# The low halves of the FFN's inner values: one VectorE instruction per pair of tiles in place of two POOL instructions

## Chip, cores and metric

One core of a Trainium2 chip. The metric is the device time of one launch in microseconds (us). TensorE is called PE below (its weight loads PEld), VectorE DVE, ScalarE ACT, GpSimd POOL, SyncE SP.

## What is computed

For 8 sequences of 256 tokens with 512 features, in float32, three blocks, each followed by a layer norm:

```python
x = layernorm(x + mixer(x))        # rms norm, 8-bit linears, convolution, scans, silu
x = layernorm(x + wkv(x, ctx))     # exponentially weighted average over time
x = layernorm(x + ffn(x))
# the ffn
h = gelu(x @ ternary(W1).T + b1)   # 512 -> 2048
y = h @ ternary(W2).T + b2         # 2048 -> 512
y = round(y / scale) * scale       # one scale for the whole tensor, from max |y|
```

## The kernel before

One sequence is one step of the outer loop. A body b works on several sequences at once, so that the engines overlap: the recurrence (prefix products and sums) of sequence b+1, the convolution of b+2, the mixer's output and the wkv average of b, and the FFN of b-1. Bodies 1 and 2 are written out, 3 to 5 are a hardware loop, 6 to 9 are written out again; steps of a sequence outside 0 to 7 fall away, so body 6 has no convolution and no quantisation of x, and bodies 7 and 8 have little more than the FFN. What comes out of the FFN goes to DRAM, and a last stage (from about 1150 us on) rounds and normalises it.

Each engine runs its own list of steps, in an order written out by hand in its `body`. The engines meet at counting semaphores: a step waits for a value, and whatever stands behind it on its engine waits with it.

The FFN of a sequence goes over 16 tiles of inner values in 8 pairs q. For each pair PE computes the tile products (`hidden`, line L1468, into `hid`); ACT applies gelu (L749) into `h` (float32) and writes the fp16 high half `hh` of the scaled value (L757); POOL computes the fp16 low half `hl`: it scales `h` in place (L505) and subtracts `hh` (L507), both 128x512. PE then multiplies both halves with W2 (`output`, L1478), two pairs behind `hidden`. Buffers hold two pairs, so:

- the gelu of pair q waits until `hl` of pair q-2 is there, and its L757 until PE has used pair q-2 (`h_used`);
- `output` of pair q waits for `hl` of pair q;
- `ffn_out` (DVE L1180) reads the sum after pair 7.

PE's order in a full body is: pairs 0, 1, 2, 3 of the FFN between other products, then `x_transposed` and `projected` of b+2, `mixer_out`, pairs 4 to 7, `conv_scales`, the last two `output`, `keys`. ACT's order puts `alpha` (L695, L696; it reads what DVE's `dt_a`, L1044, writes) between gelu 0 and gelu 1, and `sum_abs` (L708) between gelu 2 and gelu 3.

Other names of DVE lines used below: L983 and L987 `conv`, L1030 and L1036 `product_out` (L1030 reads PSUM), L1055 `inverse_prefix`, L1061 and L1064 `running_sum`, L950 to L965 `x_quantised`, L972 `projected`, L1120, L1110 and L1113 `mixer_out`, L1070 to L1078 `prefix`, L993 to L1002 `conv_scales`, L1130 `mixer_norm`, L1172 `x2_low`. On POOL: L490 `dt_b`, L527 `residual`, L496 and L499 `state`, L532 and L534 the small steps for an inverse square root, that of `mixer_norm` among them.

Of the kernel before, what the change touches and what calls it, by code (L numbers as in the profile page):

```python
# [1 line left out]

# [8 lines left out]
ALU = mybir.AluOpType  # L28
# [46 lines left out]
def wait(eng, signal, b, k=None):  # L75

    v = signal.value(b, k)
    if isinstance(v, int) and v <= 0:
        return
    eng.wait_ge(signal.sem, v)  # L80


def wait_apart(eng, held, signal, b, k=None):


    wait(eng, signal, b, k)
    eng.sem_inc(held.sem, 1)


def build(nc, x, ctxt, win, wdt, wx, wout, w1, w2, pack, rows, out, x2_dram, y_dram):  # L90
    with ExitStack() as ctx:
# [6 lines left out]
        def sig(name, per=1):  # L98
            return Signal(ctx.enter_context(nc.semaphore(name)), per)
# [25 lines left out]
        area, o = {}, 0  # L125
# [26 lines left out]
        h = tiles(area["h"], 4)  # L152
# [97 lines left out]
        hi_done, lo_done = sig("hi_done", 2), sig("lo_done", 2)  # L250
        hid_full, gelu_done = sig("hid_full", KH), sig("gelu_done", KH)
        NQ = KH // 2
        hh_done, hs2_done, hl_done, h_used = sig("hh_done", NQ), sig("hs2_done", NQ), sig("hl_done", NQ), sig("h_used", NQ - 1)
        y_done, y_out, ymx_done, ym_done = sig("y_done", 2), sig("y_out", 32), sig("ymx_done", 2), sig("ym_done")


# [170 lines left out]
        def _(pool):  # L427
# [70 lines left out]
                wait(pool, tc_done, b, half + 1)  # L498
                g.tensor_tensor(cy[:, s], cy[:, s], u[:, s], ALU.mult).then_inc(yy_done.sem, 1)  # L499

            def hidden_low(b, q):

                wait_apart(pool, pool_held, hh_done, b, q + 1)
                o = slice(2 * (q % 2), 2 * (q % 2) + 2)
                g.tensor_scalar(h[:, o], h[:, o], hscale, 0.0, ALU.mult, ALU.add).then_inc(hs2_done.sem, 1)  # L505
                wait(pool, hs2_done, b, q + 1)
                g.tensor_tensor(hl[:, o], h[:, o], hh[:, o], ALU.subtract).then_inc(hl_done.sem, 1)  # L507

            def values(b):

                wait(pool, ek_done, b)
# [59 lines left out]
            def body(b):  # L571
                at(average, b - 1)
                at(mixed_rsqrt, b - 1)
                at(x_scaled, b + 2)
                at(dt_b, b + 1, 0)
                at(hidden_low, b - 1, 0)
                at(dt_b, b + 1, 1)
                at(residual, b)
                at(hidden_low, b - 1, 1)
                at(hidden_low, b - 1, 2)  # L580
                at(hidden_low, b - 1, 3)
                at(conv, b + 2, 0)
                at(conv, b + 2, 1)
                at(hidden_low, b - 1, 4)
                at(hidden_low, b - 1, 5)
                at(hidden_low, b - 1, 6)
                at(hidden_low, b - 1, 7)
                at(mixer_rsqrt, b)
                at(state, b + 1, 0)
                at(values, b)  # L590
                at(state, b + 1, 1)
# [249 lines left out]
        def _(dve):  # L841
# [325 lines left out]
            def x2_low(b):  # L1167

                for i in range(2):
# [2 lines left out]
                    t.scalar_tensor_tensor(lo[:, s], pair[i][:].rearrange("p (c t) -> p c t", c=2), X_SCALE, hi[:, s],  # L1172
                                           ALU.mult, ALU.subtract).then_inc(lo_done.sem, 1)

            def ffn_out(b):
                for i in range(TT):
                    wait(dve, pair_full[i], b, 4)
# [86 lines left out]
            def body(b):  # L1264
# [7 lines left out]
                at(product_out, b + 1, B_OUT, 1)  # L1272
                at(dt_a, b + 1, 0)
                at(dt_a, b + 1, 1)
                at(product_out, b + 1, C_OUT, 0)
                at(inverse_prefix, b + 1, 0)
                at(inverse_prefix, b + 1, 1)
                at(product_out, b + 1, C_OUT, 1)
                at(running_sum, b + 1, 0)
                at(x_quantised, b + 2)  # L1280
                at(running_sum, b + 1, 1)
                at(projected, b + 2)
                at(mixer_out, b)
                at(conv, b + 2, 0)
                at(conv, b + 2, 1)
                at(prefix, b + 1, 0)
                at(conv_scales, b + 2)
                at(prefix, b + 1, 1)
                at(mixer_norm, b)
                at(ffn_out, b - 1)  # L1290
                at(conv_quantised, b + 2)
# [307 lines left out]
```

## Time and profile before

| | |
|---|---|
| median of 3 runs | 1218.9 us (1218.64 to 1219.69) |
| span of the profiled execution | 1219.2 us, first to last instruction |
| DVE busy | 1003.0 us, 82% |
| PE busy | 614.6 us, 50% |
| ACT busy | 520.4 us, 43% |
| POOL busy | 514.9 us, 42% |
| granted PE clock, mean | 0.749 |

The profiled execution has no time of its own in the list of runs; its span stands in for it and is 0.3 us above their median. The chain of work that ended last is 55% DVE, 18% PE, 15% issue, 7% POOL. From 365 us to 946 us five full bodies run, one each 116 us or so, and DVE is busy for some 109 us of each.

### The profile page before, as it was taken

The numbers are of one execution on the slowest core, as the hardware profiler recorded it, in microseconds if no ns is written. First come the engines' busy times: TensorE is split into PE (matmuls) and PEld (weight loads), VectorE is DVE, ScalarE is ACT, GpSimd is POOL, SyncE is SP. The second block draws the span as 40 slices with busy tenths as digits, with TensorE's granted clock in tenths as the row PEclk, the third lists the DMA queues.
The fourth block names the chain that finished last, engine by engine and source line by source line (L and its number), as shares of the span: only waits on it lengthen the run. The fifth ranks groups of instructions, "written<-read, shape, count | busy, mean of one in ns | idle before, by whom it ended". The sixth has DMA issues, their size and how long they took to land.

```text
span 1219.2 us, 11703 instructions
## 1 busy us (share of the span) xinstructions
PE 614.6 (50%) x3834; PEld 426.5 (35%) x3834; DVE 1003.0 (82%) x1381; ACT 520.4 (43%) x708; POOL 514.9 (42%) x399
## 2 busy tenths in 40 slices
PE   0310531213615873677467557765774586292900
PEld 0100421112404651454255336434542463261600
DVE  2869888969999989998999899899989997725054
ACT  6250523134126453555256345436543544352533
POOL 2544247143244465346435633553554336342411
PEclk9855775566857886798678868877887789596955
DMA  9403211001000200010020001000100010014026
GB/s 365 170 0 138 87 70 69 0 1 52 1 0 1 70 1 17 28 43 1 17 70 1 0 19 69 0 0 17 52 0 17 0 52 1 34 36 169 4 77 216
DMA packets 18397, 59.84 MB, mean 49 GB/s; under 512 B 1713, under 2 KB 1713, under 8 KB 15281
## 3 DMA queue, kind: packets, MB, share of 16 engines
q1 hardware_dynamic: 18352, 59.29, 13.2%
q8 instruction: 23, 0.38, 0.1%
q14 instruction: 22, 0.17, 0.0%
HBM read 46.70 MB, written 12.58 MB: 49 GB/s over the span
## 4 chain that ended last, share of the span: by engine, by line
DVE 55%; PE 18%; issue 15%; POOL 7%; ACT 3%; DMA 1%; DVEq 0%; SPq 0%; POOLq 0%; ACTq 0%
DVE work L983 5%; PE big L1364 5%; DVE work L1030 4%; PE pair L1478 4%; DVE work L1055 4%; PE hid L1468 3%; DVE work L1138 3%; DVE work L1036 3%; POOL work L453 2%; DVE work L1044 2%; DVE work L1014 2%; PE two L1427 2%; DVE work L1064 2%; DVE work L1082 2%; DVE work L897 2%
## 5 line engine op out<-in xcount | busy, mean ns | idle before, releaser
L1364 PE MATMUL big<-work,w_dt 128*128 128x256 bf16 x512 | 94.6, 371 | 128.7 <-DVE work L1014 93.4
L505 POOL TENSOR_SCALAR work<-work,sc 128x512 f32<-128x512 f32 x64 | 63.2, 988 | 205.0 <-ACT work L757 204.8
L1364 PE MATMUL big<-work,w_x 128*128 128x256 bf16 x1024 | 131.6, 293 | 14.0 <-issue 10.5
L1478 PE MATMUL pair<-w_late,work 128*128 128x512 f16 x512 | 125.2, 391 | 3.7 <-POOL work L507 3.7
L1468 PE MATMUL hid<-work,w_late 128*128 128x256 f16 x1024 | 123.3, 274 | 5.9 <-ACT work L749 2.8
L1364 PEld LDWEIGHTS big<-work,w_dt 128*128 128x128 fp8e4 x512 | 66.6, 132 | 158.6 <-issue 134.6
L1364 PEld LDWEIGHTS big<-work,w_x 128*128 128x128 fp8e4 x1024 | 107.3, 106 | 35.6 <-issue 16.5
L1468 PEld LDWEIGHTS hid<-work,w_late 128*128 128x128 f16 x1024 | 100.1, 98 | 28.9 <-ACT work L749 4.5
L749 ACT ACTIVATE work<-hid,pk,sc 128x256 f32<-128x256 f32 x128 | 70.3, 563 | 60.1 <-PE hid L1468 57.1
L983 DVE SCALAR_TENSOR_TENSOR work<-work,pk 128x256 f32<-128x256 f32 x128 | 81.0, 700 | 0.8 <-POOL work L483 0.8
L507 POOL TENSOR_TENSOR work<-work 128x512 f16<-128x512 f32 x64 | 79.2, 1237 | 5.3
L453 POOL TENSOR_SCALAR work<-work,sc 128x2048 f32<-128x2048 f32 x19 | 55.7, 2940 | 44.7 <-issue 25.9
L1478 PEld LDWEIGHTS pair<-w_late,work 128*128 128x128 f16 x512 | 51.4, 101 | 63.8 <-issue 13.2
L757 ACT ACTIVATE work<-work,sc 128x512 f16<-128x512 f32 x64 | 46.2, 722 | 51.4 <-PE pair L1478 49.9
L1030 DVE TENSOR_TENSOR work<-big,work 128x512 f32<-128x512 f32 x96 | 61.6, 678 | 6.2 <-PE big L1364 5.5
L1036 DVE TENSOR_SCALAR work<-work 128x1024 f32<-128x1024 f32 x48 | 60.8, 1266 | 1.7
L708 ACT ACTIVATE work<-work 128x1024 f32<-128x1024 f32 x16 | 16.9, 1057 | 105.0 <-DVE work L1064 105.0
L1364 PE MATMUL big<-work,w_in 128*128 128x256 bf16 x256 | 42.7, 342 | 30.5 <-DVE work L1030 24.7
L721 ACT ACTIVATE work<-pair,sc 128x256 f32<-128x256 f32 x32 | 12.8, 474 | 103.7 <-PE pair L1436 103.7
L496 POOL TENSOR_TENSOR work<-work 128x1024 f32<-128x1024 f32 x16 | 40.1, 2505 | 40.2 <-DVE work L1078 40.2
L477 POOL TENSOR_SCALAR work<-work,pk 128x256 f32<-128x256 f32 x64 | 41.3, 658 | 35.4 <-DVE work L972 35.3
L1055 DVE TENSOR_TENSOR_SCAN work<-work,cst 128x256 f32<-128x256 f32 x64 | 53.2, 899 | 0.0
(195 smaller groups left out, 1625.2 us busy)
## 6 DMA issues: line engine op xcount, KB each, us to landing
work<-x SPq DMA_DIRECT2D x16, 512.0 KB, 5.7
work<-w SPq DMA_DIRECT2D x8, 1024.0 KB, 4.8
work<-wx SPq DMA_DIRECT2D x7, 1024.0 KB, 23.7
w_late<-wdt SPq DMA_DIRECT2D x4, 1024.0 KB, 14.1
work<-ctxt SPq DMA_DIRECT2D x8, 512.0 KB, 4.0
x_dram<-work SPq DMA_DIRECT2D x8, 512.0 KB, 3.0
y_dram<-work SPq DMA_DIRECT2D x16, 256.0 KB, 2.0
work<-x_dram SPq DMA_DIRECT2D x8, 512.0 KB, 5.9
```

Source lines behind the costliest of these rows:

```text
L453: g.tensor_scalar(dst, src, inv[name], ROUND, ALU.mult, ALU.add).then_inc(magic_done.sem, 1)
L505: g.tensor_scalar(h[:, o], h[:, o], hscale, 0.0, ALU.mult, ALU.add).then_inc(hs2_done.sem, 1)
L507: g.tensor_tensor(hl[:, o], h[:, o], hh[:, o], ALU.subtract).then_inc(hl_done.sem, 1)
L749: s.activation(h[:, m % 4], hid[i][:], ACT.Gelu, bias=pcol("b1", m), scale=a1_scale).then_inc(gelu_done.sem, 1)
L757: s.activation(hh[:, o:o + 2], h[:, o:o + 2], ACT.Identity, scale=hscale).then_inc(hh_done.sem, 1)
L983: t.scalar_tensor_tensor(xc[:, m], xp[:, m, k:k + T], pcol("cw", TAPS * m + k), xc[:, m], ALU.mult, ALU.add).then_inc(taps_done.sem, 1)
L1030: t.tensor_tensor(dst[:, 2 * k:2 * k + 2], big[use % NB][:], rows_of(area[r], 2), ALU.mult)\
L1036: t.tensor_scalar(s, s, high, low, ALU.min, ALU.max).then_inc((zc_done, bc_done, cc_done)[n].sem, 1)
L1055: t.tensor_tensor_scan(r, r, capb, initial=1.0 / SHIFT, op0=ALU.mult, op1=ALU.min).then_inc(rp_done.sem, 1)
L1364: last = t.matmul(big[use % NB][:, j], w[:, k, n0 + j * P:n0 + (j + 1) * P], rhs[:, k], start=(k == 0), stop=(k == kn - 1))
L1468: last = t.matmul(hid[i][:], w1v[:, k, m * P:(m + 1) * P], part_[:, k], start=(k == 0 and n == 0), stop=(k == KD - 1 and n == 1))
L1478: last = t.matmul(pair[i][:], part_[:, o, i * P:(i + 1) * P], w2v[:, m], start=(m == 0 and n == 0), stop=(m == KH - 1 and n == 1))
```

## The change

The step `hidden_low(b, q)` leaves POOL's list and enters DVE's. It is one `scalar_tensor_tensor` there: `hl = h * hscale - hh`, with the same operands and the same result; `h` is no longer scaled in place, and the semaphore between the two POOL instructions goes. Nothing changes on PE, ACT and SP. (In the changed file all lines stand 17 or more lower; `hidden_low` is L1145 there.)

```diff
-            def hidden_low(b, q):
-
-                wait_apart(pool, pool_held, hh_done, b, q + 1)
-                o = slice(2 * (q % 2), 2 * (q % 2) + 2)
-                g.tensor_scalar(h[:, o], h[:, o], hscale, 0.0, ALU.mult, ALU.add).then_inc(hs2_done.sem, 1)
-                wait(pool, hs2_done, b, q + 1)
-                g.tensor_tensor(hl[:, o], h[:, o], hh[:, o], ALU.subtract).then_inc(hl_done.sem, 1)
...
+            def hidden_low(b, q):
+                wait(dve, hh_done, b, q + 1)
+                o = slice(2 * (q % 2), 2 * (q % 2) + 2)
+                t.scalar_tensor_tensor(hl[:, o], h[:, o], hscale, hh[:, o], ALU.mult, ALU.subtract).then_inc(hl_done.sem, 1)
...
                 at(dt_a, b + 1, 1)
+                at(hidden_low, b - 1, 0)
                 at(product_out, b + 1, C_OUT, 0)
                 at(inverse_prefix, b + 1, 0)
+                at(hidden_low, b - 1, 1)
                 at(inverse_prefix, b + 1, 1)
                 at(product_out, b + 1, C_OUT, 1)
                 at(running_sum, b + 1, 0)
+                at(hidden_low, b - 1, 2)
                 at(x_quantised, b + 2)
+                at(hidden_low, b - 1, 3)
                 at(running_sum, b + 1, 1)
                 at(projected, b + 2)
                 at(mixer_out, b)
+                at(hidden_low, b - 1, 4)
                 at(conv, b + 2, 0)
+                at(hidden_low, b - 1, 5)
                 at(conv, b + 2, 1)
                 at(prefix, b + 1, 0)
+                at(hidden_low, b - 1, 6)
                 at(conv_scales, b + 2)
                 at(prefix, b + 1, 1)
+                at(hidden_low, b - 1, 7)
                 at(mixer_norm, b)
                 at(ffn_out, b - 1)
```

POOL's list before, in body 2, from the second step for the inverse square root of x to the convolution (`dt_b` is L490, `residual` L527, `hidden_low` L505 and L507):

```order
L468 TENSOR_TENSOR sm<-sm,cst 128x2 [waits rst_v]
L490 TENSOR_TENSOR work<-work 128x1024 [waits bc_done,dt_done]
L505 TENSOR_SCALAR work<-work,sc 128x512 [waits hh_done]
L507 TENSOR_TENSOR work<-work 128x512 [waits hs2_done]
L490 TENSOR_TENSOR work<-work 128x1024 [waits bc_done,dt_done]
L527 TENSOR_SCALAR work<-work 128x1024 [waits xr_in]
```

The same place with the change (`dt_b` is L473 there, `residual` L502, the convolution L460):

```order
L451 TENSOR_TENSOR sm<-sm,cst 128x2 [waits rst_v]
L473 TENSOR_TENSOR work<-work 128x1024 [waits bc_done,dt_done] x2
L502 TENSOR_SCALAR work<-work 128x1024 [waits xr_in]
L460 TENSOR_SCALAR work<-work,pk 128x256 [waits big_read,xq_done]
```

The second L490 and L527 no longer stand behind a wait for `hh_done`.

DVE's list before, in body 2, from `mixer_out` (L1120, L1110, L1113) to the convolution's first half (L983, L987):

```order
L1120 SCALAR_TENSOR_TENSOR work<-two,sm,work 128x512 [waits two_full]
L1110 BN_STATS sm<-work 128x6 [waits out_read] x2
L1113 BN_AGGR sm<-sm 128x2 [waits st1_done] x2
L983 SCALAR_TENSOR_TENSOR work<-work,pk 128x256 [waits tap1_done] x4
L983 SCALAR_TENSOR_TENSOR work<-work,pk 128x256 [waits taps_done] x4
L987 TENSOR_REDUCE work<-work 128x256 [waits taps_done]
```

The same place with the change (L1087, L1077, L1080, then `hidden_low` L1145, then the convolution L950, L954):

```order
L1087 SCALAR_TENSOR_TENSOR work<-two,sm,work 128x512 [waits two_full]
L1077 BN_STATS sm<-work 128x6 [waits out_read] x2
L1080 BN_AGGR sm<-sm 128x2 [waits st1_done] x2
L1145 SCALAR_TENSOR_TENSOR work<-work,sc 128x512 [waits hh_done]
L950 SCALAR_TENSOR_TENSOR work<-work,pk 128x256 [waits tap1_done] x4
L950 SCALAR_TENSOR_TENSOR work<-work,pk 128x256 [waits taps_done] x4
L954 TENSOR_REDUCE work<-work 128x256 [waits taps_done]
L1145 SCALAR_TENSOR_TENSOR work<-work,sc 128x512 [waits hh_done]
```

The convolution now stands behind a wait of DVE for pair 4's `hh_done`, and pair 5 comes between its halves.

## Rows read from the trace of the kernel before

**Rows 1.** Table by stretches: length, then PE, PEld, DVE, ACT, POOL busy.
```profile
714.00:830.00 116.00, 75.19 (x478) 52.45 (x478) 108.70 (x151) 55.87 (x74) 54.51 (x44) 0.79 0.06 23
...
782.50:791.20 8.70, 7.85 (x51) 4.87 (x48) 4.34 (x8) 4.55 (x9) 7.12 (x10) 0.93 0.00 0
```
**Rows 2.** Groups by form: busy us, mean ns, then idle before and releaser.
```profile
L507 POOL TENSOR_TENSOR work<-work 128x512 f16<-128x512 f32 x64 | 79.2, 1237 | 5.3
L505 POOL TENSOR_SCALAR work<-work,sc 128x512 f32<-128x512 f32 x64 | 63.2, 988 | 205.0 <-ACT work L757 204.8
...
L1172 DVE SCALAR_TENSOR_TENSOR work<-pair,work 128x512 f16<-128x512 f32 x16 | 11.1, 692 | 10.8 <-ACT work L737 10.6
```
**Rows 3.** Timeline of DVE (start, us, line, count): groups of one kind.
```profile
347.03 3.25 DVE L983 SCALAR_TENSOR_TENSOR work<-work,pk 128x256 f32<-128x256 f32 x8
...
754.70 0.69 DVE L1036 TENSOR_SCALAR work<-work 128x1024 f32<-128x1024 f32 x1
...
762.17 6.87 DVE L1055 TENSOR_TENSOR_SCAN work<-work,cst 128x256 f32<-128x256 f32 x8
...
770.26 1.07 DVE L1036 TENSOR_SCALAR work<-work 128x1024 f32<-128x1024 f32 x1
...
772.50 2.44 DVE L1064 TENSOR_TENSOR_SCAN work<-cst,work 128x256 f32<-128x256 f32 x4
...
778.92 3.72 DVE L1064 TENSOR_TENSOR_SCAN work<-cst,work 128x256 f32<-128x256 f32 x4
...
792.63 4.82 DVE L983 SCALAR_TENSOR_TENSOR work<-work,pk 128x256 f32<-128x256 f32 x8
...
799.34 5.19 DVE L983 SCALAR_TENSOR_TENSOR work<-work,pk 128x256 f32<-128x256 f32 x8
...
806.42 1.31 DVE L1070 TENSOR_SCALAR work<-work 128x1024 f32<-128x1024 f32 x1
...
993.57 4.76 DVE L1055 TENSOR_TENSOR_SCAN work<-work,cst 128x256 f32<-128x256 f32 x8
```
**Rows 4.** Timeline of POOL and of DVE in body 4, around L490.
```profile
759.34 2.36 POOL L490 TENSOR_TENSOR work<-work 128x1024 f32<-128x1024 f32 x1
761.66 1.49 POOL L527 TENSOR_SCALAR work<-work 128x1024 f32<-128x1024 f32 x1
...
759.51 2.75 DVE L1036 TENSOR_SCALAR work<-work 128x1024 f32<-128x1024 f32 x1
```
**Rows 5.** Timeline of DVE in body 6, `dt_a`.
```profile
985.00 6.72 DVE L1044 TENSOR_SCALAR work<-work,sc 128x256 f32<-128x256 f32 x8
```
**Rows 6.** Timeline of ACT in body 4: first `alpha`, L757 of pair 1.
```profile
758.30 1.06 ACT L695 ACTIVATE work<-work 128x1024 f32<-128x1024 f32 x1
...
764.65 0.72 ACT L757 ACTIVATE work<-work,sc 128x512 f16<-128x512 f32 x1
```
**Rows 7.** Timeline in body 4: end of `mixer_out` on DVE, L757 of pair 4.
```profile
792.28 0.42 DVE L1113 BATCH_NORM_AGGREGATE sm<-sm 128x2 f32<-128x6 f32 x2
...
793.89 0.72 ACT L757 ACTIVATE work<-work,sc 128x512 f16<-128x512 f32 x1 [1.16 <-PE pair L1478]
```
**Rows 8.** Timeline of DVE in body 4, `ffn_out`.
```profile
823.00 1.51 DVE L1180 SCALAR_TENSOR_TENSOR work<-pair,sc,b_b 128x512 f32<-128x512 f32 x2 [0.79 <-PE pair L1478]
```
**Rows 9.** Timeline of ACT and DVE in body 6.
```profile
1005.54 1.06 ACT L708 ACTIVATE work<-work 128x1024 f32<-128x1024 f32 x1 [3.72 <-DVE work L1064]
...
1007.54 0.72 ACT L757 ACTIVATE work<-work,sc 128x512 f16<-128x512 f32 x1
...
1020.05 0.72 ACT L757 ACTIVATE work<-work,sc 128x512 f16<-128x512 f32 x1 [1.22 <-PE pair L1478]
...
1030.95 5.03 DVE L1130 TENSOR_SCALAR work<-work,sm 128x512 f32<-128x512 f32 x2 [4.29 <-PE pair L1478]
```
**Rows 10.** Timeline in body 7: L757 and L507 of pair 7.
```profile
1097.48 0.72 ACT L757 ACTIVATE work<-work,sc 128x512 f16<-128x512 f32 x1 [1.22 <-PE pair L1478]
...
1099.18 1.15 POOL L507 TENSOR_TENSOR work<-work 128x512 f16<-128x512 f32 x1
```

More of the change, by code:

```diff
@@ L252, in build @@
         NQ = KH // 2
-        hh_done, hs2_done, hl_done, h_used = sig("hh_done", NQ), sig("hs2_done", NQ), sig("hl_done", NQ), sig("h_used", NQ - 1)
+        hh_done, hl_done, h_used = sig("hh_done", NQ), sig("hl_done", NQ), sig("h_used", NQ - 1)
         y_done, y_out, ymx_done, ym_done = sig("y_done", 2), sig("y_out", 32), sig("ymx_done", 2), sig("ym_done")
@@ L575, in body @@
                 at(dt_b, b + 1, 0)
-                at(hidden_low, b - 1, 0)
                 at(dt_b, b + 1, 1)
                 at(residual, b)
-                at(hidden_low, b - 1, 1)
-                at(hidden_low, b - 1, 2)
-                at(hidden_low, b - 1, 3)
                 at(conv, b + 2, 0)
                 at(conv, b + 2, 1)
[L584 to L587, printed above, removed]
                 at(mixer_rsqrt, b)
```

## The prediction

> **What bounds the kernel now.** I read the page first, then the table by stretches, then the groups by form, then the timeline of one body, engine by engine. In body 4 DVE is busy for 108.7 of 116 us, PE for 75.2, POOL for 54.5 [rows 1], so whatever lengthens or shortens DVE's list there comes through to the end nearly whole. What DVE does not use is mostly one stretch, where it takes PE's results of `projected` and `mixer_out` as they come: from 782.5 to 791.2 it is busy for 4.34 of 8.70 us [rows 1].
>
> The second thing to see is that DVE's busy time is not all work. The same eight L983 take 3.25 us where POOL is idle and 4.82 and 5.19 us in body 4 [rows 3]; four L1064 take 2.44 and 3.72; eight L1055 take 4.76 and 6.87. Each long one lies over a POOL instruction. When L490 starts at 759.34, the L1036 that follows it at 759.51 takes 2.75 us, to the end of L490 and its own 0.69 more [rows 3, 4]. So the two engines take turns at something, for a whole instruction each, and POOL's L505 and L507 cost DVE time although POOL is itself far from being the bound.
>
> **Removed: DVE's stalls behind L505 and L507.** In body 4, by the groups against their quiet twins: L983 1.57 and 1.94; L1064 1.28; L1055 2.11, of which about 0.9 belongs to L527, which ends at 763.15, so 1.2; L1036 1.07 and L1070 1.31, where a quiet L1036 of the same kind and size takes 0.69, so 0.4 and 0.6 [rows 3, 4]. Sum 7.0 us a body. That is the gain, and it is less than half of what the two instructions occupy: 8 times (0.99 + 1.24) = 17.8 us of POOL [rows 2]. The rest ran while DVE read PSUM or waited.
>
> **Added: eight instructions.** A 128x512 `scalar_tensor_tensor` with fp16 output is there as L1172, 0.69 us [rows 2]. It reads one operand from PSUM and the new one reads both from SBUF; a quiet L983 of half the size takes 3.25 / 8 = 0.41 us [rows 3], so the price lies between 0.41 and 0.82, and I take L1172's. 8 x 0.69 = 5.5 us a body. Were this all, a body would win 1.5 us.
>
> **Moved: L490 and L527 start earlier.** Without `hidden_low` in front, the second `dt_b` (L490) is released by the end of L1036 at 755.4 and not at 759.34, and `residual` (L527) follows at once. Both now fall on `dt_a`'s eight L1044. Body 6 shows such a meeting: eight L1044 take 6.72 us there [rows 5]. Before, the pair cost L1036 2.1 and L1055 0.9, together 3.0, of 2.36 us for L490 and 1.49 for L527, whose last 1.1 or so is its own work [rows 4]: the first 0.3 of L490 ran beside L1030. Now nothing runs free, 3.4 to 3.5. Cost 0.5 us. Worse, half of `dt_a` ends 2 us later, and ACT's `alpha` waits for it. From `alpha`'s start to the end of pair 1's L757 ACT needs 765.37 - 758.30 = 7.07 us [rows 6]. With `alpha` at 760.3, pair 1 is there at about 767.4, and DVE, having done pair 0, `product_out` (2.0) and half of L1055 (2.4), comes to it at about 766.5. DVE waits: 0.8 us.
>
> **Added: waits of DVE for ACT.** For each pair I set DVE's arrival against the end of L757. Pair 0: there before. Pair 2: there long before. Pair 3: `sum_abs` and gelu 3 end 2.8 us after the first `running_sum`; pair 2 and `x_quantised` fill 3.5. No wait. Pair 4: it is the large one. Its L757 waits for PE to use pair 2, and PE takes pair 2 up only after `mixer_out` and `hidden` 4. DVE ends `mixer_out` at 792.70, L757 ends at 794.61 [rows 7], and a semaphore lies between: 2.0 us in which DVE stands. Queued behind the waiting instruction are both halves of the convolution and `prefix`, and for these wait PE's `conv_scales` and POOL's `state`, so nothing fills the hole. Pairs 5, 6, 7: the convolution (5 us) and `prefix` (4.4 us) lie between, ACT is ahead. `hl` of pairs 4 to 7 comes later than before, but pair 7 is the only one that PE then needs soon: it stands behind `prefix`, and `output` 7 starts 0.7 us later than DVE's list would else allow. Before `ffn_out` DVE idles 0.79 us [rows 8], which covers it.
>
> **Sum of a full body.** -7.0 + 5.5 + 0.5 + 0.8 + 2.0 = +1.8. Two small ones against each other: relief in the second `running_sum` (1.3, less 0.7 for pair 3) ends where DVE waits for PE anyway and is lost, +0.6; pair 7 is covered, -0.7. So +1.7 a body, and five bodies (1 to 5) give +8.5.
>
> **Body 6.** It has no `x_quantised` and no convolution to lie between the pairs. Entry as above, +0.5 (L1044 was already long); pair 1's wait 1.1; pair 3: DVE arrives 0.7 us after the first `running_sum` and L757 ends 2.7 us after `sum_abs` starts (1005.54 to 1008.26) [rows 9], a wait of 2.2; relief there 1.7, four instructions 2.8 of which one is in the entry. That makes some +3.7 at `mixer_out`. Then pair 4 waits 2.0 and pair 5, straight behind it, 2.8 more (PE paces a pair at 3.47 us, so L757 of pair 5 ends at 1020.77 [rows 9]). Against this stand 2.7 of relief in `prefix`, the 4.29 idle and about 4 of stall at L1130 [rows 9]; L496 and L499 fall on `prefix` in its place and cost about 4.7. Net from `mixer_out` to `ffn_out` about +1.5. Body 6: +5.
>
> **Bodies 7 and 8.** DVE is nearly free, and `hl` is ready sooner. For pair 7 it was ready at 1100.33, 2.13 us after L757 ended [rows 10]; now 0.1 + 0.69. That is 1.35 a body, and 0.6 more in body 7, where `mixer_norm` no longer waits for POOL's small steps behind L507: -3.3 together. Before pair 7 PE sets the pace and nothing is gained.
>
> **Total.** 8.5 + 5 - 3.3 = +10.2 on the span of 1219.2, 1229.4; less the 0.3 by which the span lies above the median, 1229 us.
>
> **A rule against this change.** The Trainium skill, "Perfetto Trace Analysis", section "Optimizing Scalar/DVE Operations", says that where DVE is saturated some of its work may be given to ACT or even GpSimd, and that between GpSimd and DVE this might not help, since they share an SBUF read port. The change goes the other way. By the first half of that rule alone the 44 us of rival 4 would be lost; the trace bears out the second half, since L983 takes 5.19 us beside POOL and 3.25 alone [rows 3], and by it the 7.0 and the 5.5 stand against each other as above.
>
> **Rivals.**
>
> (1) *Relief wins; faster.* The waits for ACT do not add to the path: L490 and L527 slip in where DVE reads PSUM, so that neither the 0.5 nor the 0.8 arises, and the 2.0 us at pair 4 come out of the 4.4 us that DVE idles just ahead of it, because with the relief before them PE's `projected` and `mixer_out` run earlier. Then a body gives 5.5 - 7.0 = -1.5, bodies 1 to 6 give -9, the tail -3.3: 1206.6. It decides from the point where the waits and the moved stalls come to less than 1.5 a body. For it: the relief can be read from the rows, while the waits are worked out. Against it: PE's order ties pair 4 to `mixer_out`, since `output` 2 stands behind it, and an earlier `mixer_out` moves DVE's arrival as much as pair 4. Chance 0.17.
>
> (2) *The waits and moved stalls are half as long.* About 0 a body and +2 in body 6, less 3.3: 1218. Chance 0.13.
>
> (3) *The stall moves into the new instruction; much slower.* The new instruction reads two operands from SBUF. If it loses a turn to L496 once in a body (pair 6 stands directly in front of it) it costs up to 2.3 us, by L490, of the same size [rows 4]: 6 x 2.3 = 14 on top, 1243. The Trainium skill, "SBUF — State Buffer", section "Who interferes with whom", says that a DVE instruction with two SBUF inputs contends with a GpSimd instruction that reads SBUF, and that the later one blocks fully. Against it: L496 is released by the instruction in front of pair 6 and needs a semaphore, so DVE should be first. Chance 0.07.
>
> (4) *Only the load counts.* The stalls behind L505 and L507 are taken over by POOL's other work, which slides into the same places: 64 x 0.69 = 44 less the tail, about 1259. Against it: the other POOL steps are released by DVE and ACT, not by `hidden_low`, except L490 and L527. Chance 0.03.
>
> My forecast, 1222 to 1237: 0.60.
>
> **Range and chances.** About 0.2% is what a measurement of this kernel can tell from no change, so the same means 1216.5 to 1221.3. Unknown costs around 1229: the price of the instruction (0.41 to 0.82 by 64 gives -18 to +8, though the size of L1172 makes the low end unlikely), pair 4 (1.5 to 2.5), body 6 (2 to 8). I leave out half of rival 1 and rivals 3 and 4: 1211 to 1240. Slower 0.69, same 0.13, faster 0.18.
>
> **What the changed profile would show.** DVE busy up by little or down (5.5 against 7.0 a body); POOL busy at about 375; L983 in groups of eight at 3.25; a new group L1145 of 64 at about 0.69 with idle time in front of it of some 25 to 30 us, released by ACT's L757, most of it at pair 4; L1044 stretched to about 6 in each body as in body 6. An L1145 of over 1 us on average would speak for rival 3; L983 still at 5 us for rival 4; idle in front of L1145 under 10 us for rival 1, and the forecast would be wrong.

## The result

| | before | change |
|---|---|---|
| median | 1219.3 us (1218.64 to 1220.82) | 1226.55 us (1225.12 to 1227.02) |
| ratio | | 1.006, 95% interval 1.0045 to 1.0074 |
| span of the profiled execution | 1219.2 us | 1224.8 us |
| DVE busy | 1003.0 us | 1003.9 us |
| POOL busy | 514.9 us | 371.5 us |

The change is slower by 0.6%, inside the forecast range and 2.5 us below the forecast of 1229. The profiled execution of the change has a time of its own, 1226.59 us, 1.8 us above its span.

**DVE's groups.** From the page of the changed kernel, line, engine, operation, tiles, count, then busy us, mean ns, and idle time before them with what ended it:

```profile
PE 619.4 (51%) x3826; PEld 428.1 (35%) x3834; DVE 1003.9 (82%) x1445; ACT 521.6 (43%) x708; POOL 371.5 (30%) x271
...
L1145 DVE SCALAR_TENSOR_TENSOR work<-work,sc 128x512 f16<-128x512 f32 x64 | 47.8, 746 | 62.1 <-ACT work L724 62.1
...
L950 DVE SCALAR_TENSOR_TENSOR work<-work,pk 128x256 f32<-128x256 f32 x128 | 63.3, 565 | 0.8 <-POOL work L466 0.8
```

The groups by form of the kernel before, for `conv`, `product_out`, `inverse_prefix`, `running_sum` and `dt_a`:

```profile
L983 DVE SCALAR_TENSOR_TENSOR work<-work,pk 128x256 f32<-128x256 f32 x128 | 81.0, 700 | 0.8 <-POOL work L483 0.8
...
L1036 DVE TENSOR_SCALAR work<-work 128x1024 f32<-128x1024 f32 x48 | 60.8, 1266 | 1.7
L1055 DVE TENSOR_TENSOR_SCAN work<-work,cst 128x256 f32<-128x256 f32 x64 | 53.2, 899 | 0.0
L1064 DVE TENSOR_TENSOR_SCAN work<-cst,work 128x256 f32<-128x256 f32 x64 | 48.1, 812 | 0.5
...
L1044 DVE TENSOR_SCALAR work<-work,sc 128x256 f32<-128x256 f32 x64 | 32.5, 578 | 0.0
```

With the change (L950, L1003, L1022, L1031, L1011 in the same order) they take 63.3, 52.4, 43.3, 39.0 and 40.0 us. So 45 us of DVE time are given back in four groups, 7.5 are lost in one, smaller groups give some 9, and 47.8 are spent on L1145: DVE is as busy as before. What is new is in front of L1145: DVE idles 62.1 us there. Some 22 of these lie in bodies 1 to 6, the other 40 in the last two, where DVE has little else to do.

**Where the time goes, body by body.** The first scan of `wkv` in a body (L1138 before, L1105 with the change) is a good mark. Body 4 begins and ends, on DVE's timeline of the kernel before, here:

```profile
716.53 3.99 DVE L1138 TENSOR_TENSOR_SCAN work<-sc,work 128x256 f32<-128x256 f32 x3
...
832.54 3.99 DVE L1138 TENSOR_TENSOR_SCAN work<-sc,work 128x256 f32<-128x256 f32 x3
```

and with the change here:

```profile
719.30 2.83 DVE L1105 TENSOR_TENSOR_SCAN work<-sc,work 128x256 f32<-128x256 f32 x1
...
835.49 3.41 DVE L1105 TENSOR_TENSOR_SCAN work<-sc,work 128x256 f32<-128x256 f32 x2
```

| from mark to mark, us | before | change | |
|---|---|---|---|
| start to body 1's mark | 371.81 | 371.03 | -0.8 |
| body 1 | 112.96 | 115.41 | +2.4 |
| bodies 2 to 5 | 463.83 | 465.17 | +1.3 |
| body 6 | 94.11 | 99.32 | +5.2 |
| body 7 and all behind it | 176.5 | 173.9 | -2.6 |

Bodies 2 to 5 lose 0.3 us each; body 6 loses most of what there is to lose, body 1 2.4 us (more on that below), and the tail gives 2.6 back.

**Body 4 in rows.** Timeline of DVE and POOL (start, us) with the change:

```profile
758.07 5.42 DVE L1011 TENSOR_SCALAR work<-work,sc 128x256 f32<-128x256 f32 x8
758.31 2.38 POOL L473 TENSOR_TENSOR work<-work 128x1024 f32<-128x1024 f32 x1 [10.44 <-DVE work L1003]
760.66 1.08 POOL L502 TENSOR_SCALAR work<-work 128x1024 f32<-128x1024 f32 x1
...
769.34 0.75 DVE L1145 SCALAR_TENSOR_TENSOR work<-work,sc 128x512 f16<-128x512 f32 x1 [0.91 <-ACT work L724]
...
797.77 0.75 DVE L1145 SCALAR_TENSOR_TENSOR work<-work,sc 128x512 f16<-128x512 f32 x1 [1.95 <-ACT work L724]
...
798.44 3.25 DVE L950 SCALAR_TENSOR_TENSOR work<-work,pk 128x256 f32<-128x256 f32 x8
...
825.85 1.61 DVE L1152 SCALAR_TENSOR_TENSOR work<-pair,sc,b_b 128x512 f32<-128x512 f32 x2 [0.21 <-PE pair L1458]
```

The list of DVE in body 4, added up in both traces, each instruction from its start to the next one's, less idle time, gives against before: `conv` -3.5, `product_out` -2.4, `inverse_prefix` -2.0, `running_sum` -1.2, `prefix` -0.6, `dt_a` +2.45, small ones 0: **-7.3**. L1145: **+5.3**. Idle before L1145: **+2.9**, before other lines **-0.6**. Sum +0.2, which is what the marks say. The mean of bodies 1 to 5, reckoned in the same way, is -7.6, +5.3, +2.9 and +0.2, in all +0.8, a fifth of the marks' +3.8. So body 4 stands for the others in all but the last term.

### The profile page after: what moved, and what is told of

The parts are those of the page before. It is cut to its first block, busy times and chain, and to the rows that moved or that the text cites. A ratio compares the mean times of both kernels' runs of the same rounds, so it can differ in the third digit from the quotient of the medians.

```text
span 1224.8 us, 11567 instructions
## 1 busy us (share of the span) xinstructions
PE 619.4 (51%) x3826; PEld 428.1 (35%) x3834; DVE 1003.9 (82%) x1445; ACT 521.6 (43%) x708; POOL 371.5 (30%) x271
## 4 chain that ended last, share of the span: by engine, by line
DVE 52%; issue 19%; PE 15%; POOL 6%; ACT 6%; DMA 1%; DVEq 0%; SPq 0%; POOLq 0%; ACTq 0%
DVE work L997 4%; PE big L1344 4%; PE pair L1458 3%; DVE work L950 3%; DVE work L1105 3%; DVE work L1041 3%; DVE work L1011 2%; POOL work L436 2%; PE hid L1448 2%; DVE work L981 2%; PE two L1407 2%; DVE work L1003 2%; DVE work L1049 2%; DVE work L864 2%; DVE work L1022 2%
## 5 line engine op out<-in xcount | busy, mean ns | idle before, releaser
L1344 PE MATMUL big<-work,w_x 128*128 128x256 bf16 x1024 | 135.0, 297 | 20.1 <-DVE work L997 11.2
L1458 PE MATMUL pair<-w_late,work 128*128 128x512 f16 x512 | 128.2, 398 | 7.5 <-DVE work L1145 7.3
L1145 DVE SCALAR_TENSOR_TENSOR work<-work,sc 128x512 f16<-128x512 f32 x64 | 47.8, 746 | 62.1 <-ACT work L724 62.1
L460 POOL TENSOR_SCALAR work<-work,pk 128x256 f32<-128x256 f32 x64 | 41.3, 658 | 149.2 <-DVE work L939 149.1
L479 POOL TENSOR_TENSOR work<-work 128x1024 f32<-128x1024 f32 x16 | 42.7, 2671 | 119.4 <-DVE work L1045 119.4
L724 ACT ACTIVATE work<-work,sc 128x512 f16<-128x512 f32 x64 | 46.2, 722 | 51.8 <-PE pair L1458 50.4
L950 DVE SCALAR_TENSOR_TENSOR work<-work,pk 128x256 f32<-128x256 f32 x128 | 63.3, 565 | 0.8 <-POOL work L466 0.8
L473 POOL TENSOR_TENSOR work<-work 128x1024 f32<-128x1024 f32 x16 | 38.0, 2372 | 77.7 <-DVE work L1003 77.7
L1003 DVE TENSOR_SCALAR work<-work 128x1024 f32<-128x1024 f32 x48 | 52.4, 1091 | 1.7
L1041 DVE TENSOR_TENSOR_SCAN work<-work 128x256 f32<-128x256 f32 x64 | 45.6, 774 | 0.6
```

The costliest lines, as they stand in the source:

```text
L479: g.tensor_tensor(u[:, s], u[:, s], al[:, s], ALU.mult).then_inc(hs_done.sem, 1)
L724: s.activation(hh[:, o:o + 2], h[:, o:o + 2], ACT.Identity, scale=hscale).then_inc(hh_done.sem, 1)
L950: t.scalar_tensor_tensor(xc[:, m], xp[:, m, k:k + T], pcol("cw", TAPS * m + k), xc[:, m], ALU.mult, ALU.add).then_inc(taps_done.sem, 1)
L1003: t.tensor_scalar(s, s, high, low, ALU.min, ALU.max).then_inc((zc_done, bc_done, cc_done)[n].sem, 1)
L1041: t.tensor_tensor_scan(al[:, m], al[:, m], fl[:, m], initial=SHIFT, op0=ALU.mult, op1=ALU.mult)\
L1145: t.scalar_tensor_tensor(hl[:, o], h[:, o], hscale, hh[:, o], ALU.mult, ALU.subtract).then_inc(hl_done.sem, 1)
```

## Experiments

Times of the runs below are beside the kernel before on the same chip: 1220.5 us for nolow, poolorder, late4 and late, 1220.3 us for the others. The change stands with its own interval, beside 1219.3 us. A period is the mean of bodies 2 to 5, mark to mark.

| | median us | ratio, 95% | period | body 6 |
|---|---|---|---|---|
| before | | | 116.0 | 94.1 |
| change | 1226.55 | 1.0045 to 1.0074 | 116.3 | 99.3 |
| nolow | 1176.39 | 0.961 to 0.9656 | 109.4 | 83.1 |
| poolreads | 1277.88 | 1.045 to 1.0485 | 123.4 | 110.5 |
| poolwrites | 1229.84 | 1.0057 to 1.009 | 116.1 | 98.8 |
| twice | 1250.18 | 1.0225 to 1.0259 | 120.7 | 102.7 |
| poolorder | 1223.43 | 1.0011 to 1.0039 | 115.9 | 94.1 |
| late4 | 1219.7 | 0.9986 to 1.0008 | 114.9 | 100.5 |
| pairone | 1224.59 | 1.0022 to 1.0048 | 116.1 | 99.9 |
| six | 1215.33 | 0.9946 to 0.9974 | 116.0 | 90.8 |
| late | 1202.73 | 0.9835 to 0.9874 | 113.7 | 90.0 |
| late45 | 1202.25 | 0.9834 to 0.9875 | 113.8 | 89.9 |

The two sides of the exchange come first (what DVE gains, what it pays), then the waits, then the order.

### nolow: neither engine computes the low halves

From the changed kernel; `hl` is zeroed once and never written, so PE's products of the low half multiply zeros and their part is missing from the output. PE, ACT's gelu and `ffn_out` wait for `hh_done` where they waited for `hl_done`. The main lines:

```diff
+                link(t.memset(area["hl"], 0.0))
...
-                t.scalar_tensor_tensor(hl[:, o], h[:, o], hscale, hh[:, o], ALU.mult, ALU.subtract).then_inc(hl_done.sem, 1)
...
-                wait(pe, hl_done, b, q + 1)
+                wait(pe, hh_done, b, q + 1)
```

> The low halves are computed by no engine: hl is set to zero once, and everyone who waited for it waits for the high half. Against the kernel before (1219) this removes both POOL instructions. Theory A: the 7.0 us of VectorE stalls a full body go, less what is lost where VectorE waits for PE, and 3 to 4 us in body 6 and some 3 in the tail: 1178 to 1186. Rival B (POOL's instructions cost VectorE nothing, other POOL work takes their place): 1214 to 1217, the tail alone.

It gave 1176.39 us, below the 1178 to 1186 expected. Against before, DVE's list of body 4 is 7.15 us shorter and its idle time 0.46 longer. So two POOL instructions for each of eight pairs cost DVE 7 us in a body while DVE computes none of them: the forecast's 7.0. (L490 and L527 start earlier here too, as in the change; that is about 0.2 of the 7.15, see the part on the moved pair below.) Body 6 fell by 11.0 us, where 3 to 4 were expected. By the periods the low halves cost 116.0 - 109.4 = 6.6 us a body before and 116.3 - 109.4 = 6.9 with the change. So in bodies 2 to 5 6.6 are exchanged for 6.9.

### poolreads and poolwrites: what POOL does while it runs

Both keep the change on DVE and let POOL work at its old places in its list, on an area that nobody uses.

```diff
+            def spin(b, q):
+                wait(pool, hh_done, b, q + 1)
...
+                g.tensor_scalar(scr, norm_b[:], hscale, 0.0, ALU.mult, ALU.add).then_inc(scr_done.sem, 1)
...
+                g.tensor_tensor(scr, scr, b2_b[:], ALU.subtract).then_inc(scr_done.sem, 1)
```

That is poolreads; poolwrites has three of these instead:

```diff
+                g.memset(scr, 0.0).then_inc(scr_done.sem, 1)
```

> The change, with POOL executing its two instructions of before (scale and subtract, 128x512, float32) at the same places of its order again, on an idle area whose result nobody uses. DVE keeps the low halves. Theory A, what the change gains is that DVE no longer stands still beside POOL's two instructions: the stalls come back, 6.5 us per full body (what leaving out the low halves altogether took off the period of the kernel before), so 116.2 to 122.7 us, 6 bodies: 1226.5 + 39 = 1265 us, 1250 to 1270. Theory B, POOL's instructions cost DVE nothing and the change's gain comes from elsewhere (such as the earlier hand-over of hl): 1225 to 1230 us.

> As the run before, but POOL's work in these places is three memsets of 128x512 float32, which read nothing from SBUF and only write it. Theory A, any running POOL instruction stops DVE: stalls as large as in the run before for the same POOL time, 1245 to 1270 us. Theory B (the Trainium skill, SBUF - State Buffer, section Who interferes with whom: a DVE instruction with two SBUF inputs contends only with a GpSimd operation that reads SBUF): the convolution's instructions (L950) keep their 565 ns, only single-input forms get longer, 1226 to 1236 us.

Poolreads gave 1277.88 us, above the 1250 to 1270 expected: body 4 lost 6.7 us against the change, nearly the 6.5 reckoned (7.1 on the mean of bodies 2 to 5), but body 6 lost 11.2 and what is behind it 7.2. Poolwrites gave 1229.84, in the range of theory B, although POOL was busy 107 us more than in the change. DVE's and POOL's timeline of poolreads, at `dt_a` (L1028, POOL idle but for the end), at `inverse_prefix` (L1039) and at the convolution (L967 is the change's L950):

```profile
778.83 2.67 DVE L1028 TENSOR_SCALAR work<-work,sc 128x256 f32<-128x256 f32 x8
...
784.47 5.38 DVE L1039 TENSOR_TENSOR_SCAN work<-work,cst 128x256 f32<-128x256 f32 x4
...
822.09 1.06 POOL L489 TENSOR_SCALAR work<-norm_b,sc 128x512 f32<-128x512 f32 x1 [1.45 <-ACT work L741]
822.50 6.07 DVE L967 SCALAR_TENSOR_TENSOR work<-work,pk 128x256 f32<-128x256 f32 x8
823.23 1.32 POOL L491 TENSOR_TENSOR work<-work,b_b 128x512 f32<-128x512 f32 x1
825.56 0.94 POOL L489 TENSOR_SCALAR work<-norm_b,sc 128x512 f32<-128x512 f32 x1 [1.01 <-ACT work L741]
826.58 1.31 POOL L491 TENSOR_TENSOR work<-work,b_b 128x512 f32<-128x512 f32 x1
...
830.46 1.16 DVE L1162 SCALAR_TENSOR_TENSOR work<-work,sc 128x512 f16<-128x512 f32 x1
```

and poolwrites, first a `product_out` of one input (L1021), then the convolution (L968):

```profile
772.61 0.80 DVE L1021 TENSOR_SCALAR work<-work 128x1024 f32<-128x1024 f32 x1
773.02 0.86 POOL L492 MEMSET work<- 128x512 f32 x1 [0.15 <-POOL work L492]
...
797.70 0.53 POOL L489 MEMSET work<- 128x512 f32 x1 [1.70 <-ACT work L742]
798.17 3.25 DVE L968 SCALAR_TENSOR_TENSOR work<-work,pk 128x256 f32<-128x256 f32 x8
798.38 0.53 POOL L492 MEMSET work<- 128x512 f32 x1 [0.15 <-POOL work L489]
799.06 0.53 POOL L492 MEMSET work<- 128x512 f32 x1 [0.15 <-POOL work L492]
...
801.17 0.53 POOL L489 MEMSET work<- 128x512 f32 x1 [1.59 <-ACT work L742]
```

Eight convolution instructions take 6.07 us beside four POOL instructions that read, and 3.25, the quiet time, beside four that only write. (The memsets are shorter and cover 1.4 us of the 3.25, where the reading instructions cover 4.2 of the 6.07; but over the whole trace 55 L968 that meet only memsets take 476 ns on average, as the 56 that meet nothing.) Four L1039 take 5.38 where 2.43 is quiet. The new instruction is no exception: 1.16 us beside a reading POOL, 0.74 otherwise. For a DVE instruction with two SBUF inputs it is POOL's reading that counts. The Trainium skill, "SBUF — State Buffer", section "Who interferes with whom", says just that of a DVE instruction with two SBUF inputs; the trace agrees. For `tensor_scalar`, which has one tensor input, it is not reading alone: in poolwrites sixteen L1029 (`dt_a`) that meet only memsets take 601 ns on average where 405 is quiet, the L1021 above takes 0.80 where 0.69 is quiet, and its memset 0.86 instead of 0.53. These losses are small because a memset is short: at most 0.4 us for one instruction. How such an instruction fares beside a long POOL instruction that only writes, no run here shows.

### twice: a second new instruction behind each

```diff
                 t.scalar_tensor_tensor(hl[:, o], h[:, o], hscale, hh[:, o], ALU.mult, ALU.subtract).then_inc(hl_done.sem, 1)
...
+                t.scalar_tensor_tensor(scr, norm_b[:], hscale, b2_b[:], ALU.mult, ALU.subtract).then_inc(scr_done.sem, 1)
```

> The change, with a second VectorE instruction of the same form and size (128x512, two SBUF inputs, fp16 to an idle area) behind each of the 64 low halves. It measures what one such instruction costs by itself. Theory A, DVE's list is the bound in the bodies and the low half's step of 0.66 us in the change's trace is its price: 8 x 0.66 = 5.3 us more per full body (period 116.2 to 121.5 us), 5.3 in body 6, and up to 10.6 in the two last bodies, where the waits before the low halves (some 40 us) can hide them: 1226.5 + 32 to 42 = 1258 to 1269 us. Theory B, DVE is not what sets a body's length and its waits take the extra load: 1226 to 1232 us.

It gave 1250.18 us: 24 us for 64 instructions, 0.37 each, between the two theories and nearer to A. Per full body it is 4.4 us, 0.55 each, in body 6 3.4, behind it 0.9. The step from one instruction to the next is 0.66 us; part of it went into idle time that DVE would have had anyway (in body 4 its waits fell by 1.5 us). Where a second instruction fell on a POOL instruction it was stretched (their mean is 941 ns, against 746 for the first ones); that it paid in place of an instruction behind it, which had paid before, fits the list of body 4, which is 5.2 us longer and not more. A DVE instruction's price in this loop is thus its step, less what the next wait takes back.

### poolorder: the moved pair alone

From the kernel before, POOL takes `dt_b` 1 and `residual` ahead of the first `hidden_low`:

```diff
                 at(dt_b, b + 1, 0)
-                at(hidden_low, b - 1, 0)
                 at(dt_b, b + 1, 1)
                 at(residual, b)
+                at(hidden_low, b - 1, 0)
```

> The kernel before with one thing of the change, which follows from it without being written: on POOL the second dt_b and residual go ahead of pair 0's low half. The prediction put it at +0.5 us a body for the stalls and let ScalarE's alpha come 2 us later: 1220 to 1222. By the changed kernel's trace the stalls are 0.1 to 0.4 us a body less than before: 1217 to 1219.

The runs gave 1223.43 us, 3 us above before and above both ranges; but they spread from 1221.08 to 1227.07, and the profiled one (1221.13, among the fastest) has a span of 1219.3 and the same period and body 6 as before. Its timeline:

```profile
753.50 6.71 DVE L1044 TENSOR_SCALAR work<-work,sc 128x256 f32<-128x256 f32 x8
753.73 2.37 POOL L490 TENSOR_TENSOR work<-work 128x1024 f32<-128x1024 f32 x1 [10.45 <-DVE work L1036]
...
761.45 0.69 DVE L1036 TENSOR_SCALAR work<-work 128x1024 f32<-128x1024 f32 x1
762.05 4.76 DVE L1055 TENSOR_TENSOR_SCAN work<-work,cst 128x256 f32<-128x256 f32 x8
```

`dt_a` 6.71, L1036 0.69, `inverse_prefix` 4.76: 12.2 us, against 2.97 + 2.75 + 6.87 = 12.6 before [rows 3, 4]. But these three do not show the pair alone, since the low halves behind it on POOL start later too: pair 0's now stretches `dt_a` as well, and pair 1's has moved from `inverse_prefix` to `running_sum`, which is 1.3 us longer. Over the whole list of body 4 DVE's work is 0.8 us longer, and its waits are 0.9 shorter. What the pair itself costs is read from the two L1044 that it stretches, 2.44 and 1.13 us where 0.41 is quiet: 2.75 us, against 2.9 before. So within this trace the move changes who pays and hardly how much; the 3 us of the median aren't in it, and where they are stays open.

### late4, pairone and late: the waits for ACT

Late4 moves pairs 4 and 5 behind the convolution's halves in bodies 1 to 5; pairone moves pair 1 behind both halves of `inverse_prefix`; late does both, and reorders body 6. In short, without the `if` that tells the bodies apart (the comments are not in the code):

```diff
                 at(inverse_prefix, b + 1, 0)
-                at(hidden_low, b - 1, 1)
                 at(inverse_prefix, b + 1, 1)
+                at(hidden_low, b - 1, 1)          # pairone, late
...
                 at(mixer_out, b)
-                at(hidden_low, b - 1, 4)
                 at(conv, b + 2, 0)
-                at(hidden_low, b - 1, 5)
+                at(hidden_low, b - 1, 4)          # late4, late
                 at(conv, b + 2, 1)
+                at(hidden_low, b - 1, 5)          # late4, late
```

> The change with pairs 4 and 5 alone moved, behind the first and the second half of the convolution, in bodies 1 to 5. Theory A: pair 4's wait of 1.95 us a body goes and nothing takes its place: 1226.5 - 9.8, so 1216 to 1218. Rival B: 1225 to 1227. If a later low half made PE or ScalarE late instead (pair 5 now comes 5 us later), the gain would be under 5 us.

> The change, with pair 1's low half behind both halves of inverse_prefix instead of between them, in every body, and nothing else. Theory A, DVE's wait of about 0.9 us for ACT at pair 1 is paid in each full body: each loses 0.9 to 1.1 us (the difference of the periods of the two faster variants, 115.0 and 114.0), so 1226.5 - 6 = 1220 to 1222 us. Theory B, the wait is only handed on (pair 2 or PE's first output late, DVE waiting at pair 4 all the longer), and it was worth something only together with the moved pair 4: 1225 to 1228 us.

Late4 gave 1219.7 us, somewhat more than expected, and level with before. Pair 4's 1.95 us are gone from each body and 1.0 of them is won in body 4, where 0.9 come back at L939, at which DVE takes PE's `projected`. Over bodies 1 to 5 8.0 of the 9.9 us are won, and L939 has only 0.3 more in all; body 6, which is the change's, took 1.2 more. Pairone gave 1224.59, 0.4 below the range of theory B: the 0.9 us before pair 1 are gone too, and 0.1 is won in body 4; 0.7 come back at L939 and 0.2 before `ffn_out`. DVE's timeline of pairone at the place where the rest went:

```profile
768.59 0.72 DVE L1145 SCALAR_TENSOR_TENSOR work<-work,sc 128x512 f16<-128x512 f32 x1
...
784.64 0.69 DVE L939 TENSOR_TENSOR work<-big,work 128x512 f32<-128x512 f32 x1 [1.01 <-PE big L1344]
```

In the change this second L939 waits 0.31 us. PE's 32 products of `projected` are the reason. PE's timeline and the table by stretches (length, then PE, PEld, DVE, ACT, POOL busy, granted clock), in the change, the first stretch being the one ahead of the products:

```profile
784.28 4.75 PE L1344 MATMUL big<-work,w_in 128*128 128x256 bf16 x32
...
781.00:784.20 3.20, 1.92 (x10) 1.39 (x11) 3.17 (x6) 1.02 (x1) 0.00 (x0) 0.50 0.00 0
784.30:789.00 4.70, 4.70 (x33) 3.62 (x33) 3.48 (x6) 3.48 (x7) 1.77 (x4) 0.78 0.00 0
```

and in pairone:

```profile
780.98 5.58 PE L1344 MATMUL big<-work,w_in 128*128 128x256 bf16 x32
...
781.00:786.50 5.50, 5.50 (x33) 4.22 (x33) 3.66 (x6) 3.38 (x7) 2.06 (x4) 0.64 0.00 0
```

The same 32 products take 0.8 us longer at a granted clock of 0.64 than at 0.78; in late they take 5.67 at 0.62. Ahead of them the clock is at 0.50, its lower level of 1.2 GHz, PE having stood idle for 3.8 us (4.4 in pairone) before its last small products. In stretches of 0.3 us the granted clock goes from 0.50 to 1.00 (2.4 GHz) at 786.3 in the change, 2.0 us into the 32, and at 784.9 in pairone, 3.9 us into them; before it was 3.2. Where it comes up differs by as much as a wait that one removes. But it is not a matter of the order of DVE's list alone. In late it differs from body to body, though 3 to 5 are the same code (bodies 3 and 4):

```profile
660.06 4.71 PE L1361 MATMUL big<-work,w_in 128*128 128x256 bf16 x32
...
773.98 5.67 PE L1361 MATMUL big<-work,w_in 128*128 128x256 bf16 x32
```

It isn't noise either: late45 repeats these times to 0.1 us (4.70 and 5.64).

In pairone the 32 take 5.57 to 5.86 us in all of bodies 2 to 5, in the change 4.69 to 5.21, so there the loss is steady: over bodies 1 to 5 the waits before pair 1 fell by 4.4 us, while those before L939 grew by 2.4 and those before `ffn_out` by 1.2. The step from late4 to late gives 1.1 us in body 4 (1.2 on the mean of bodies 2 to 5), and L939's waits don't grow by it (2.19 to 1.94 us in body 4). So pair 1's wait was worth something only together with the move of pair 4, as theory B has it; that late4 has already lost what the clock can take is an explanation that fits and that no run isolates.

> The change with its waits of VectorE for ScalarE taken out by order alone: pair 1 after both halves of inverse_prefix, pairs 4 and 5 each behind one half of the convolution, and in body 6 pair 3 behind the second running_sum, pairs 4 and 5 behind the first prefix, 6 and 7 behind the second. Theory A (VectorE's list is the path, the two engines take turns, and the waits of 2.9 us a full body and 7.7 us in body 6 are what turned a gain into a loss): 1226.5 - 5 x 2.5 to 2.9 - 6 to 7, so 1206 to 1208. Rival B (VectorE's added load is what costs, the waits are slack that another wait replaces): 1223 to 1226.

Late gave 1202.73 us, below the range of its theory A; body 6 gave 9.4 us and not 6 to 7. It is 1.5% faster than the kernel before and some 2% faster than the change; with late45, level with it, it is **the best version found**. No L1145 waits in bodies 1 to 5, and what is left over nolow, 113.7 - 109.4 = 4.3 us or 0.54 for each instruction, is what twice gives for one. Here is body 4 around the convolution:

```profile
786.36 3.34 DVE L950 SCALAR_TENSOR_TENSOR work<-work,pk 128x256 f32<-128x256 f32 x8
...
791.58 0.74 DVE L1145 SCALAR_TENSOR_TENSOR work<-work,sc 128x512 f16<-128x512 f32 x1
```

### six: body 6 alone

The change's order for body 6 alone, again in short:

```diff
                 at(running_sum, b + 1, 1)
+                at(hidden_low, b - 1, 3)          # was ahead of it
...
                 at(mixer_out, b)
                 at(prefix, b + 1, 0)
+                at(hidden_low, b - 1, 4)          # 4 and 5: were ahead of it
+                at(hidden_low, b - 1, 5)
                 at(prefix, b + 1, 1)
+                at(hidden_low, b - 1, 6)
+                at(hidden_low, b - 1, 7)
```

> The change, with only body 6 in the order of the faster variant: pair 3 behind the second running sum, pairs 4 and 5 behind the first prefix product, pairs 6 and 7 behind the second. Bodies 1 to 5 are those of the change. Theory A, the loss of body 6 (99.3 us against 94.1 before) is DVE's four waits for ACT's high halves and nothing else: body 6 falls by 7 to 9 us, 1217 to 1220 us. Theory B, the waits only move behind body 6 (the sums of pairs 6 and 7 are late in the tail): body 6 is shorter but the tail longer, 1223 to 1227 us.

It gave 1215.33 us, 11 less than the change and just below the expected range. Body 6 fell by 8.6 us, more than its whole loss; body 7 and what is behind gave 1.2, bodies 2 to 5, in which nothing differs, 1.1, and body 1, in which nothing differs either, 1.9. Body 6 of the change on DVE's timeline, where L1145 of pairs 3, 4 and 5 waits, and `prefix` meets POOL's `state`:

```profile
1010.60 0.75 DVE L1145 SCALAR_TENSOR_TENSOR work<-work,sc 128x512 f16<-128x512 f32 x1 [2.15 <-ACT work L724]
...
1023.24 0.75 DVE L1145 SCALAR_TENSOR_TENSOR work<-work,sc 128x512 f16<-128x512 f32 x1 [2.01 <-ACT work L724]
...
1026.71 0.75 DVE L1145 SCALAR_TENSOR_TENSOR work<-work,sc 128x512 f16<-128x512 f32 x1 [2.72 <-ACT work L724]
...
1032.38 2.85 DVE L1037 TENSOR_SCALAR work<-work 128x1024 f32<-128x1024 f32 x1
...
1035.26 4.46 DVE L1041 TENSOR_TENSOR_SCAN work<-work 128x256 f32<-128x256 f32 x4
```

and in six:

```profile
1016.74 0.66 DVE L1037 TENSOR_SCALAR work<-work 128x1024 f32<-128x1024 f32 x1
1017.44 2.44 DVE L1041 TENSOR_TENSOR_SCAN work<-work 128x256 f32<-128x256 f32 x4
...
1023.06 1.50 DVE L1145 SCALAR_TENSOR_TENSOR work<-work,sc 128x512 f16<-128x512 f32 x1 [1.27 <-ACT work L724]
...
1025.20 2.44 DVE L1041 TENSOR_TENSOR_SCAN work<-work 128x256 f32<-128x256 f32 x4
```

Waits of 7.7 us before L1145 became 2.5, the 2.0 us before `ffn_out` went, and so did the 4.2 us of stall in `prefix`, of which 1.8 come back at `mixer_norm` and 0.7 at pair 5's L1145 (1.50 us). So theory A had the size, but the waits for ACT's high halves are only 5.2 of it.

### late45: pair 5 one step earlier

Against late:

```diff
                 at(hidden_low, b - 1, 4)
+                at(hidden_low, b - 1, 5)
                 at(conv, b + 2, 1)
-                at(hidden_low, b - 1, 5)
```

> The variant with all low halves placed late, but pairs 4 and 5 together between the two halves of the convolution (before: pair 5 behind the second half). Theory A, PE needs pair 5's low half by then and its later products are what DVE's first transposed rows of the next sequence wait for: the 0.7 us per full body that moving pair 4 had cost come back, 1202.7 - 3 = 1198 to 1201 us. Theory B, PE has other work for these 8 us and nothing waits: 1201.5 to 1204 us, the same within the measurement.

It gave 1202.25 us, a period of 113.8, and the waits before L939 as in late: theory B. The return at L939 isn't pair 5's doing.

## Why the prediction was right

**Removed stalls: right.** -7.0 was forecast; nolow shows -7.15 in body 4, 0.2 of it the moved pair's; when POOL reads again, in poolreads, body 4 is 6.7 us longer, waits and all. L950's groups are at 3.25 as forecast for L983.

**Price of the instruction: nearly right.** 5.5 forecast from L1172, 5.3 in the trace (eight steps of 0.66), and 0.55 each at the margin.

**The moved pair: wrong, in the step "nothing runs free".** +0.5 was forecast, 3.4 to 3.5 us for the whole of L490 and L527. `dt_a` takes 5.42 us with them and 2.67 alone (poolreads, where POOL is idle but for the end): 2.75 us. A POOL instruction of 2.38 us cost DVE one of about 2.0 (L1011: 2.44 where 0.41 is quiet), one of 1.08 about 0.7 (1.13): the L1011 that was under way when L473 started took its usual 0.41 us. Before, the pair had cost 2.9 (2.05 at L1036, 0.86 at L1055), so the move gains about 0.2 where 0.5 was to be lost. Poolorder has the same 2.75.

**Waits: right.** Pair 1: 0.8 forecast, 0.91 measured; from the body's mark `alpha` came 1.2 us later and not 2, and DVE arrived 0.8 earlier than forecast, which is why the wait is the same. Pair 4: 2.0 and 1.95. The other pairs: none forecast and none there. The sign to look for was short, though: 25 to 30 us of idle time in front of L1145 left out the last two bodies, which bring it to 62.1 and cost nothing.

**Re-coupling: wrong in body 4, in the step that the relief ahead of `projected` "is lost".** -0.1 was forecast, -0.6 measured. The waits before `projected` did not grow (1.32 us before, 1.28 with the change), though PE started its 32 products 0.9 us later from the mark: they took 4.75 us and not 5.32, since PE's clock came up after 2.0 us and not 3.2. `ffn_out` waits 0.21 and not 0.79 us [rows 8], which is the cover for pair 7 that was forecast. The clock was luck: over bodies 1 to 5 together these waits grew by 2.8 us, 0.55 a body where +0.6 was forecast, and those before `ffn_out` fell by 0.34 a body where 0.7 was.

These two steps are 1.3 of the 1.5 us by which the forecast of +1.7 for a full body was above the +0.2 of body 4. Summed over five bodies the marks say +3.8 against +8.5. There it is DVE's list that came out shorter than forecast, by 1.3 us a body (-2.3 against -1.0): the moved pair is half of it, the new instruction's price 0.2, and the remaining 0.4 lie in the stalls removed. Of the 3.8 body 1 has 2.4; but six, whose body 1 is the change's to the letter, needs 113.56 us there and the change 115.41. PE's 32 products of body 1, in the change and in six:

```profile
433.71 5.84 PE L1344 MATMUL big<-work,w_in 128*128 128x256 bf16 x32
...
433.72 4.70 PE L1361 MATMUL big<-work,w_in 128*128 128x256 bf16 x32
```

The waits before L939 are 2.29 and 0.64 us. So the same code can do without most of the 2.4. Whether it is chance is open: before has 4.71 too, and most of the traces with the low halves off POOL have 5.5 to 6.2.

**Body 6: right, +5.2 against +5, in part by offsetting errors.** Its waits sum to 7.7 us and the forecast's to 8.1; the idle and the stall at L1130 [rows 9] are gone, 8.1 us; the stall of `state` on `prefix` is there, 4.2 us for the 4.7 forecast. Up to `mixer_out` it lost 2.9 and not 3.7 (the forecast's own terms add up to 4.2): `dt_a` is 1.3 us shorter than in rows 5. Not forecast behind it: `ffn_out` waits 2.0 us more.

**Bodies 7 and 8: -2.6 against -3.3.** From the end of the last high half (L757, L724 with the change) to the end of `ffn_out`, body 7 took 5.5 us before and 3.5 with the change, body 8 4.9 and 3.5: the 1.95 and 1.35 forecast. Not forecast: the FFN of body 7 up to that point is 1.7 us later from the mark, and the last stage is 1.3 shorter; why is open.

**The base.** The span of 1219.2 us was taken for a time. Each run's time is 1.7 to 1.8 us above its span (1226.59 and 1224.8; 1201.83 and 1200.1), so the profiled execution of before took about 1221 by this estimate, at the slow end of its runs. Between the spans the change costs 5.6 us, between the medians 7.3. Span against span the forecast was 1229.4 for a measured 1224.8, so a part of its nearness to the median (1229 and 1226.55) is luck with the base. The forecast of +10.2 was thus high by 3 to 4.6. A full body is the step to blame: its sum was 4.7 us too high over five, and the stretch ahead of body 1 (-0.8) and the tail (-2.6 for -3.3) nearly cancel.

**Rivals.** (1), relief wins, was right in one point (moving L490 and L527 costs nothing) and not in the others: the waits at pairs 1 and 4 stayed whole, and `projected` ran faster in body 4 but did not start earlier. (3) is possible in kind, as 1.16 us beside a reading POOL shows, but did not arise at pair 6. (4) fell with L950's groups at 3.25 us and a time of 1226.6 for its 1259.

## What to carry to other kernels

A step that moves to DVE from POOL, whose instructions stall DVE's here, is neither a free gain nor a full cost: write down what the stall was (here 7.3 us of DVE's list in body 4) and what the instruction costs in its new place (5.3) before looking at the waits (2.9), and then place it where its input is long there. The same eight instructions cost 7.3 us over the kernel before, or gained 18, by their places alone. A wait that is removed pays only if the next meeting with another engine moves along (pairone: 0.9 us removed in a body, 0.2 won), so look at that meeting first; and compare several bodies and not one, since with PE's clock the 32 products ahead of that meeting varied by 1 us between bodies of the same code. And bodies at the edge of a pipeline, which lack the work that covers waits, want an order of their own (9 of the 24 us between the change and late came from one).

## What was not expected of the hardware

- POOL memsets of 128x512 (0.53 us each, 24 in a body) run beside two-input DVE instructions at no cost, 3.25 us for eight L968; beside `tensor_scalar` of one tensor input both lose some: L1021 0.80 for 0.69 us, the memset 0.86 for 0.53.
- A stalled DVE instruction pays less than the POOL instruction's length: 2.0 of 2.38 and 0.7 of 1.08 us.
- 32 products of `projected` took 4.75, 5.32, 5.58 and 5.67 us in body 4 of four kernels, at granted clocks of 0.78 (change), 0.70 (before), 0.64 (pairone) and 0.62 (late), and 4.71 and 5.67 in two bodies of late that are the same code.
